# Maxima and sums over partitions: by products and VectorE instead of GpSimd's all-reduce; blocks of 128 queries instead of 64

## The chip, the cores and the metric

One core of one Trainium2 chip runs the whole program. The metric is device time in microseconds (us) from the start of the program to its end, as the median of several runs. Names of engines: TensorE (PE in the rows; PEld is its weight load), VectorE (DVE), ScalarE (ACT), GpSimd (POOL) and SyncE (SP), which issues the DMAs.

## What is computed

Two decoder layers over x of shape 2 x 512 x 128 (batch, tokens, channels), 16 heads of 8 channels. Each layer has three sublayers, each followed by a residual and a layer norm:

```python
x = layernorm(x + linear_attention(x))          # layer 0: sigmoid features, no softmax
x = layernorm(x + cross_attention(x, ctx))      # softmax over 32 context keys, with masks
x = layernorm(x + ffn_uint8(x))                 # quantised by ONE maximum over the whole tensor
x = layernorm(x + causal_attention(x))          # layer 1: softmax over 512 keys
x = layernorm(x + cross_attention(x, ctx))
x = layernorm(x + ffn_ternary(x))               # weights scaled by mean |W| over the whole tensor
```

The parts around the change:

```python
def quant_act_uint8(x):                          # in layer 0's feed-forward, on x and on h
    s = maximum(max(x), 1e-8) / 255.0            # max over all 2*512*128 (or *512) elements
    return clip(round(x / s), 0, 255) * s
h = relu(quant(x) @ quant(w1).T + b1)
y = quant(h) @ quant(w2).T + b2                  # b2 is rounded to multiples of s_h * s_w

def cross(q, k, v):                              # 16 heads, 512 queries, 32 keys
    p = exp(scores - rowmax); out = (p @ v) / p.sum(keys)

w_scale = clip(mean(abs(W)), 1e-5)               # ternary weights of layer 1, W1 and W2
```

## The kernel before, in words

The program is written by hand, one instruction stream per engine, ordered by semaphores; nothing plans it. The order of the calls in each engine's stream is the order of work. Everything after the first loads stays in SBUF, apart from a bounce through HBM ahead of the causal attention. Tokens are tiled into 8 tiles of 128; batch b has the tiles 4b to 4b+3. Most stages run batch 0, then batch 1, so that one batch's work on one engine covers the other's.

**Cross attention** (`cross(l, n)` in the TensorE, ScalarE and VectorE streams; n is 0 for layer 0 and 1 for layer 1). Heads are handled in four groups of four (`GROUPS`), so a row of 128 is 4 heads x 32 keys. TensorE makes scores by token (L1119, mask L1122), VectorE takes the maxima over keys (L752) and splits them into bf16 parts (L761, L762), TensorE transposes them (L1129), ScalarE copies them (L568), TensorE makes the scores by key with the maxima subtracted (L1137, L1140, L1142), and ScalarE exponentiates (L573) into PT. Then, per batch: `weigh(b)` makes the unnormalised output (L1150) and, with one-hot weights `gather`, the sums over keys (L1155): QB blocks of 512/QB queries, each block for four head groups, landing in PSUM as 128 rows (4 groups x 8 blocks x 4 heads) by 64 columns. VectorE clamps them (L771, first attention only) and takes reciprocals (L773); `spread_sums(b)` brings them back to channels x queries by QB products with `spread` (L1163); VectorE multiplies (L776); `project_out(b)` is L1092 and the residual L744. An f32 product is two instructions in the rows, a transpose is one. The order on TensorE is weigh(0), spread_sums(0), weigh(1), project_out(0), spread_sums(1), project_out(1).

**Ternary weights.** VectorE sums |W| per partition (`ternary_sums`, L791, after `block_values(0)`, ahead of `cross(1, 0)`), GpSimd adds over partitions by `partition_all_reduce` (L489), VectorE makes the scales (`ternary_scales`, L798, L799, also ahead of `cross(1, 0)`), and GpSimd rounds the weights (`integers`, L473 to L477). TensorE transposes all rounded weights after `cross(1, 0)` (L1255).

**First feed-forward.** VectorE takes the maximum of x per partition (L901 for batch 0, L905 for batch 1, L906 joins them), GpSimd's all-reduce (L497) gives the maximum over all partitions, VectorE makes the scale (L908, L909) and the integers of x (L911, L913). TensorE multiplies (L1273), ScalarE applies relu (L632), VectorE takes maxima (L926, L928), GpSimd all-reduces again (L499), VectorE makes the scale of h (L930, L931, semaphore `h_scales`). Behind `h_scales` three engines go on at once: VectorE scales and rounds batch 0 of h (L937, L941) and rounds batch 1 (L946), which ScalarE scaled (L638); TensorE multiplies (L1279); GpSimd makes the rounded bias and adds it to x (L503 to L507, then L509 once a batch, into XB). The residual (L952, L954) needs the product and XB.

**Layer norm.** VectorE statistics (L721, L724, L729), GpSimd takes the power −1/2 (L456) and the bias (L459), ScalarE applies it to batch 0 (L538), VectorE to batch 1 (L735). GpSimd adds the next bias (L465).

Of the kernel before, what the change touches and what calls it, by code (L numbers as in the profile page):

```python
# [20 lines left out]
AX = mybir.AxisListType  # L21
RMAX = bass.bass_isa.ReduceOp.max
RADD = bass.bass_isa.ReduceOp.add
# [3 lines left out]
P = 128  # L27
# [14 lines left out]
QB = 8  # L42
# [34 lines left out]
def constants():  # L77
# [24 lines left out]
    put("gather", np.arange(GROUP)[None, None, :] == 4 * m + p[:, None, None] // S2)  # L102
# [60 lines left out]
def build(nc, x, xT, wT, cols, rows, consts, ctxT, w1, w2, g1, g2, m0, m1, out):  # L163
    ctx = ExitStack()
    with ctx:
# [120 lines left out]
        gall = sb("gall", [P, 2])  # L286
# [112 lines left out]
        def _(pool):  # L399
# [87 lines left out]
            for n in range(2):  # L487
                pool.wait_ge(sem("gabs_ready"), n + 1)
                nc.gpsimd.partition_all_reduce(gall[:, n:n + 1], gsum[:, n:n + 1], P, RADD).then_inc(sem("gall_ready"), 1)  # L489
# [5 lines left out]

            pool.wait_ge(sem("xmax_ready"), 1)
            nc.gpsimd.partition_all_reduce(fall[:, 0:1], fs[:, 0:1], P, RMAX).then_inc(sem("xall_ready"), 1)  # L497
            pool.wait_ge(sem("hmax_ready"), 1)
            nc.gpsimd.partition_all_reduce(fall[:, 1:2], fs[:, 1:2], P, RMAX).then_inc(sem("hall_ready"), 1)  # L499

# [205 lines left out]
        def _(dve):  # L706
# [40 lines left out]
            def cross(l, n):  # L747
                if n == 0:
                    dve.wait_ge(sem("ns_cleared"), 1)
                for b in range(B):  # L750
# [12 lines left out]
                    else:  # L763
                        step(nc.vector.tensor_copy(high, m))
                        nc.vector.tensor_tensor(low, m, high, ALU.subtract).then_inc(sem("xm_split"), 1)
                for b in range(B):
# [6 lines left out]
                    nc.vector.reciprocal(xz[:, b, :], total).then_inc(sem("xz_ready"), 1)  # L773
                    dve.wait_ge(sem("xz_psum"), B * n + b + 1)
# [19 lines left out]
            def ternary_scales():  # L794

                for n, g in enumerate(("g1n", "g2n")):
                    dve.wait_ge(sem("gall_ready"), n + 1)
                    step(nc.vector.tensor_scalar(ws[:, 5 + n:6 + n], gall[:, n:n + 1], 1.0 / (F * D), 1e-5, ALU.mult, ALU.max))  # L798
                    nc.vector.reciprocal(winv[:, 5 + n:6 + n], ws[:, 5 + n:6 + n]).then_inc(sem(g + "_scaled"), 1)  # L799
# [88 lines left out]
            for b in range(B):  # L888
# [8 lines left out]
            ternary_sums()  # L897
            ternary_scales()
            cross(1, 0)
            layer_norm(1, attn_residual(1, 1),  # L900
                       lambda: nc.vector.tensor_reduce(fs[:, 2:3], X[0][:, batch(0), :], AX.XY, ALU.max))  # L901
# [3 lines left out]
            step(nc.vector.tensor_reduce(fs[:, 3:4], X[0][:, batch(1), :], AX.XY, ALU.max))  # L905
            nc.vector.tensor_tensor(fs[:, 0:1], fs[:, 2:3], fs[:, 3:4], ALU.max).then_inc(sem("xmax_ready"), 1)  # L906
# [578 lines left out]
```

## Time and profile before

| | us |
|---|---|
| three runs | 309.3, 307.53, 307.45 |
| median | 307.53 |
| profiled execution | 305.21 |
| its span | 303.4 |
| TensorE matmul busy | 199.6 (66%) |
| TensorE weight load busy | 127.7 (42%) |
| VectorE busy | 179.6 (59%) |
| ScalarE busy | 121.2 (40%) |
| GpSimd busy | 67.8 (22%) |

The span runs from the first to the last instruction of the profiled execution; its own time is 1.8 us longer. Times in rows count from the span's start. TensorE's granted clock was 0.77 of 2.4 GHz on average.

### The profile page before, as it was taken

The page shows a single profiled execution, that of the slowest core. Times are in us where ns is not written, and L with a number is a line of the kernel's source. Part 1 is how long each engine was busy: PE and PEld are TensorE (multiplying, and loading weights), DVE is VectorE, ACT ScalarE, POOL GpSimd, SP SyncE. Part 2 cuts the span into 40 slices and gives each one's busy share as a digit, 9 for nine tenths or more (in the row PEclk, how much of TensorE's full clock was granted, in tenths as well). Part 3 has the DMA queues.
Part 4 walks back from the last instruction along what each step waited for, and adds up shares of the span by engine and source line. Part 5 has one row for each costly group of instructions (what it writes and reads, how often), then busy time and mean ns, then how long its engine had stood idle before and what let it go on. Part 6 is the DMA issues. An engine that isn't in the chain of part 4 may idle for free.

```text
span 303.4 us, 5525 instructions
## 1 busy us (share of the span) xinstructions
PE 199.6 (66%) x2264; PEld 127.7 (42%) x2266; DVE 179.6 (59%) x451; ACT 121.2 (40%) x182; POOL 67.8 (22%) x110
## 2 busy tenths in 40 slices
PE   3994793967842140735999999998973979503650
PEld 1484792534730040423555455554451535501440
DVE  0397477471375937557957686673026331688894
ACT  0530412145043701440266676666742224026652
POOL 6159364117020034400101110011005000140002
PEclk9985578599885755695589999999998559955555
DMA  7990000000000000279690000000000000000002
GB/s 186 410 222 3 0 1 0 2 0 2 2 1 1 1 0 0 74 217 197 216 132 0 2 2 2 3 2 2 2 1 0 2 0 4 0 0 1 0 2 69
DMA packets 11737, 13.38 MB, mean 44 GB/s; under 512 B 1088, under 2 KB 10816, under 8 KB 11584
## 3 DMA queue, kind: packets, MB, share of 16 engines
q1 hardware_dynamic: 11712, 13.03, 16.6%
q8 instruction: 18, 0.29, 0.4%
q14 instruction: 7, 0.06, 0.1%
HBM read 9.36 MB, written 3.67 MB: 43 GB/s over the span
## 4 chain that ended last, share of the span: by engine, by line
PE 40%; DVE 33%; issue 9%; ACT 6%; DMA 5%; POOL 4%; SPq 1%; another core or an unknown queue 0%; POOLq 0%; DVEq 0%; ACTq 0%
PE ps L1378 7%; DVE negm L981 3%; DMA KU<-bounceK 3%; PE ps L1353 3%; PE ps L1163 2%; PE ps L1230 2%; ACT X L538 2%; POOL rstd L456 2%; DVE stats L721 2%; DVE negm L983 2%; PE ps L1311 2%; PE ps L1137 2%; PE ps L1357 2%; PE ps L1324 2%; DVE hmax L926 2%
## 5 line engine op out<-in xcount | busy, mean ns | idle before, releaser
L456 POOL TENSOR_TENSOR rstd<-varp,half 128x4 f32<-128x4 f32 x12 | 12.3, 1023 | 93.1 <-DVE varp L729 93.1
L668 ACT ACTIVATE HH<-ps 128x1024 f32<-128x1024 f32 x20 | 20.5, 1025 | 14.9 <-PE ps L1311 14.9
L1324 PE MATMUL ps<-KU,QS 48*128 48x512 bf16 (+3 forms) x128 | 20.7, 346 | 7.7 <-DMA KU<-bounceK 7.5
L668 ACT ACTIVATE KU<-ps 128x1024 f32<-128x1024 f32 x20 | 20.3, 1026 | 12.8 <-PE ps L1311 12.8
L1105 PE MATMUL ps<-K,X 128*128 128x128 f32 x32 | 7.5, 376 | 24.3 <-ACT X L538 23.1
L538 ACT ACTIVATE X<-RES,nbias,rstd 128x128 f32<-128x128 f32 x24 | 9.9, 482 | 32.4 <-POOL nbias L459 32.4
L1353 PE MATMUL ps<-QS,KU 48*128 48x512 bf16 (+3 forms) x128 | 20.1, 311 | 3.7 <-DVE negm L981 2.5
L981 DVE TENSOR_REDUCE negm<-ps 128x2 f32<-128x1024 f32 x16 | 18.9, 1220 | 6.0 <-PE ps L1311 6.0
L1357 PE MATMUL ps<-NST,pickB 64*128 64x512 bf16 (+3 forms) x128 | 19.8, 310 | 0.0
L520 POOL CAST NS<-negm 128x16 bf16<-128x16 f32 x8 | 1.6, 198 | 74.9 <-issue 51.0
L1105 PEld LDWEIGHTS ps<-K,X 128*128 128x128 f32 x32 | 5.0, 190 | 28.1 <-ACT X L538 19.0
L1311 PE MATMUL ps<-causalB,halvesB 64*128 64x128 bf16 (+1 forms) x256 | 16.3, 225 | 0.0
L983 DVE TENSOR_REDUCE negm<-ps 128x2 f32<-128x768 f32 x16 | 15.2, 952 | 1.7 <-PE ps L1311 1.7
L1311 PE MATMUL ps<-causalTB,halvesB 64*128 64x64 bf16 (+1 forms) x256 | 15.6, 206 | 0.0
L1311 PEld LDWEIGHTS ps<-causalB,halvesB 64*128 64x128 bf16 x256 | 13.6, 107 | 4.5 <-issue 1.9
L1311 PEld LDWEIGHTS ps<-causalTB,halvesB 64*128 64x128 bf16 x256 | 12.3, 97 | 7.2 <-issue 1.4
L995 DVE RECIPROCAL rz<-ps 128x16 f32<-128x16 f32 x8 | 2.1, 258 | 21.2 <-PE ps L1389 21.2
L1378 PE MATMUL ps<-KU,VA 128*32 128x256 f32 (+3 forms) x128 | 13.0, 442 | 1.2 <-ACT KU L668 1.2
L1378 PE MATMUL ps<-HH,VA 128*32 128x512 f32 (+3 forms) x128 | 13.3, 445 | 0.7 <-ACT KU L668 0.7
L752 DVE TENSOR_REDUCE xneg<-ps 128x64 f32<-128x2048 f32 x4 | 9.2, 2290 | 7.7 <-PE ps L1122 7.7
L986 DVE TENSOR_REDUCE negm<-ps 128x4 f32<-128x1024 f32 x8 | 9.8, 1222 | 6.5 <-PE ps L1311 6.5
L1324 PEld LDWEIGHTS ps<-KU,QS 48*128 48x128 bf16 x128 | 7.0, 103 | 14.3 <-issue 13.0
(244 smaller groups left out, 507.7 us busy)
## 6 DMA issues: line engine op xcount, KB each, us to landing
K<-in_consts SPq DMA_DIRECT2D x1, 1284.0 KB, 12.0
QS<-bounceQ SPq DMA_DIRECT2D x4, 288.0 KB, 6.4
KU<-bounceK SPq DMA_DIRECT2D x4, 288.0 KB, 6.9
W<-in_wT SPq DMA_DIRECT2D x1, 832.0 KB, 8.3
bounceQ<-scratch SPq DMA_DIRECT2D x2, 384.0 KB, 5.6
bounceK<-scratch SPq DMA_DIRECT2D x2, 384.0 KB, 5.7
R<-in_rows SPq DMA_DIRECT2D x1, 704.0 KB, 8.7
XTQ<-in_xT SPq DMA_DIRECT2D x1, 512.0 KB, 3.8
```

The costliest lines, as they stand in the source:

```text
L456: power = nc.gpsimd.tensor_tensor(rstd[:, sl], varp[:, sl], half[:, sl], ALU.pow)
L538: last = nc.scalar.activation(X[(l + 1) % 2][:, t, :], RES[:, t, :], ACT.Identity, bias=nbias[:, t:t + 1], scale=rstd[:, t:t + 1])
L668: nc.scalar.activation(probabilities(m), banks(place2(m)).rearrange("p a b -> p (a b)"), ACT.Exp, scale=SCALE).then_inc(sem("aexp_ready"), 1)
L981: last = nc.vector.tensor_reduce(negm[:, t0 + 3, h:h + 2], s, AX.X, ALU.max, negate=True)
L983: nc.vector.tensor_reduce(negm[:, t0 + 2, h:h + 2], s[:, :, 0:3 * P], AX.X, ALU.max, negate=True)
L986: last = nc.vector.tensor_reduce(negm[:, t0 + 1, h:h + QUAD].rearrange("p (r u) -> p u r", u=2), s.rearrange("p u (r k) -> p u r k", r=2), ...
L1105: last = nc.tensor.transpose(first_bank(l, b)[:, tile(i)], X[l % 2][:, b * TB + i, :], k("ident"))
L1311: last = mm(o[:, at], halvesB[half, a, :], rows[half, a, at], start=False, stop=True, skip_group_check=True)
L1324: mm(s[:, u, at:at + P * (i + 1)], QS[rows, pair, tile(t0 + i)], KS[rows, pair, t0 * P:(t0 + i + 1) * P], start=True, stop=True)
L1353: mm(s[:, u, at:at + P * (TB - i)], KS[rows, pair, tile(t0 + i)], QS[rows, pair, (t0 + i) * P:(t0 + TB) * P], start=True, stop=False)
L1357: mm(s[:, u, at:at + P * (TB - i)], pickB[rows, pair % 2, :], NST[rows, g % 2, i * P:S], start=False, stop=True)
L1378: last = mm(bank(6)[EW * j:EW * (j + 1), i * P:S], VA[:, b * TB + i, g * QUAD % H + j, :], p[:, c:c + P * (TB - i)], start=(i == 0), stop= ...
```

## The change

The maxima are now laid out along the free dimension by a product: the per-partition column, broadcast to a 128 x 128 stationary operand, times the identity gives 128 rows that each hold all 128 values, and VectorE reduces along them. The ternary sums are a product with a matrix of ones, which leaves the total in every partition. `QB` goes from 8 to 4; the tables `gather` and `spread` in the constants follow it and get shorter. The sums and scales of the ternary weights move into `cross(1, 0)` of VectorE.

```diff
-QB = 8
+QB = 4
...
-    put("gather", np.arange(GROUP)[None, None, :] == 4 * m + p[:, None, None] // S2)
+    put("gather", np.arange(GROUP)[None, None, :] % (GROUPS * QB) == 4 * m + p[:, None, None] // S2)
...
-            for n in range(2):
-                pool.wait_ge(sem("gabs_ready"), n + 1)
-                nc.gpsimd.partition_all_reduce(gall[:, n:n + 1], gsum[:, n:n + 1], P, RADD).then_inc(sem("gall_ready"), 1)
...
-            pool.wait_ge(sem("xmax_ready"), 1)
-            nc.gpsimd.partition_all_reduce(fall[:, 0:1], fs[:, 0:1], P, RMAX).then_inc(sem("xall_ready"), 1)
-            pool.wait_ge(sem("hmax_ready"), 1)
-            nc.gpsimd.partition_all_reduce(fall[:, 1:2], fs[:, 1:2], P, RMAX).then_inc(sem("hall_ready"), 1)
...
+                if n == 0:
+                    ternary_sums()
                 for b in range(B):
                     dve.wait_ge(sem("xo_psum"), B * n + b + 1)
...
                     nc.vector.reciprocal(xz[:, b, :], total).then_inc(sem("xz_ready"), 1)
+                    if n == 0 and b == 0:
+                        ternary_scales()
                     dve.wait_ge(sem("xz_psum"), B * n + b + 1)
...
-                    dve.wait_ge(sem("gall_ready"), n + 1)
-                    step(nc.vector.tensor_scalar(ws[:, 5 + n:6 + n], gall[:, n:n + 1], 1.0 / (F * D), 1e-5, ALU.mult, ALU.max))
+                    step(nc.vector.tensor_scalar(ws[:, 5 + n:6 + n], ps[:, 1, S // 2 + n:S // 2 + n + 1], 1.0 / (F * D), 1e-5, ALU.mult, ALU.max))
...
-            ternary_sums()
-            ternary_scales()
             cross(1, 0)
             layer_norm(1, attn_residual(1, 1),
-                       lambda: nc.vector.tensor_reduce(fs[:, 2:3], X[0][:, batch(0), :], AX.XY, ALU.max))
+                       lambda: nc.vector.tensor_reduce(fs[:, 2:3], X[0][:, batch(0), :], AX.XY, ALU.max).then_inc(sem("xmax_ready"), 1))
...
-            step(nc.vector.tensor_reduce(fs[:, 3:4], X[0][:, batch(1), :], AX.XY, ALU.max))
-            nc.vector.tensor_tensor(fs[:, 0:1], fs[:, 2:3], fs[:, 3:4], ALU.max).then_inc(sem("xmax_ready"), 1)
-            dve.wait_ge(sem("xall_ready"), 1)
+            nc.vector.tensor_reduce(fs[:, 3:4], X[0][:, batch(1), :], AX.XY, ALU.max).then_inc(sem("xmax_ready"), 1)
+            dve.wait_ge(sem("xall_psum"), 1)
+            step(nc.vector.tensor_reduce(fall[:, 0:1], ps[:, 7, 0:B * P], AX.X, ALU.max))
...
-            dve.wait_ge(sem("hall_ready"), 1)
+            dve.wait_ge(sem("hall_psum"), 1)
+            step(nc.vector.tensor_reduce(fall[:, 1:2], ps[:, 5, 0:P], AX.X, ALU.max))
...
+                    if n == 0 and b == 0:
+                        pe.wait_ge(sem("gabs_ready"), 2)
+                        last = mm(ps[:, 1, S // 2:S // 2 + 2], ones[:, :], gsum[:, :], start=True, stop=True)
                     last.then_inc(sem("xo_psum"), 1)
...
             transpose_x(2, 0)
             transpose_x(2, 1)
 
+            def spread(dst, column):
+
+                return mm(dst, column.to_broadcast([P, P]), k("ident"), start=True, stop=True)
+
+            for b in range(B):
+                pe.wait_ge(sem("xmax_ready"), b + 1)
+                last = spread(ps[:, 7, tile(b)], fs[:, 2 + b:3 + b])
+            last.then_inc(sem("xall_psum"), 1)
...
                 mm(bank(n % 4), WQT["w1n"][:, tile(j)], XQT[:, b * S:(b + 1) * S], start=True, stop=True).then_inc(sem("fh_psum"), 1)
+            pe.wait_ge(sem("hmax_ready"), 1)
+            spread(ps[:, 5, 0:P], fs[:, 1:2]).then_inc(sem("hall_psum"), 1)
```

## Rows read from the trace of the kernel before

**Rows 1.** The chain of waits in order: start us, us, what

```profile
90.49 3.32 issue
...
94.22 0.16 DVE fs L908
...
104.11 0.17 DVE fs L931
...
104.33 6.28 issue
```

**Rows 2.** GpSimd's timeline: start, us, line, operation, count [idle before it]

```profile
60.77 0.78 POOL L489 PARTITION_ALL_REDUCE gall<-gsum  x2 [5.66 <-issue]
...
93.81 0.38 POOL L497 PARTITION_ALL_REDUCE fall<-fs  x1 [5.94 <-issue]
103.54 0.35 POOL L499 PARTITION_ALL_REDUCE fall<-fs  x1 [9.36 <-DVE fs L928]
110.60 0.61 POOL L503 TENSOR_SCALAR irow<-iwrow,fs 128x128 f32<-128x128 f32 x1 [6.71 <-issue]
```

**Rows 3.** The timeline of TensorE and VectorE in the first cross attention

```profile
59.08 0.33 PE L1122 MATMUL ps<-repB,MB 32*128 32x128 bf16 x4
...
63.52 0.23 PE L1122 MATMUL ps<-repB,MB 32*128 32x128 bf16 x4
...
64.69 0.40 PE L1129 MATMUL ps<-identB,NS 128*128 128x128 bf16 x4 [0.93 <-DVE NS L762]
...
72.44 0.23 DVE L771 TENSOR_SCALAR rowsum<-ps 128x64 f32<-128x64 f32 x1 [5.12 <-PE ps L1155]
```

**Rows 4.** The chain of waits: sums of a cross attention, reciprocals

```profile
72.70 0.56 DVE xz L773
...
97.27 0.95 DVE iwrow L922
...
252.85 0.94 PE ps L1155 x64
...
254.42 2.00 PE ps L1163 x16
...
258.31 1.09 PE ps L1092 x8
```

**Rows 5.** Timeline: small products at half clock; the page's group of 1024-column reductions

```profile
27.61 1.01 PE L1224 MATMUL ps<-ones,OT 128*128 128x1 f32 x4 [3.57 <-DVE OT L853]
...
89.62 1.12 PE L1105 MATMUL ps<-K,X 128*128 128x128 f32 x4 [1.08 <-DVE X L735]
...
90.53 0.64 PE L1264 MATMUL ps<-K,ws 128*128 128x128 f32 x2
...
L981 DVE TENSOR_REDUCE negm<-ps 128x2 f32<-128x1024 f32 x16 | 18.9, 1220 | 6.0 <-PE ps L1311 6.0
```

**Rows 6.** Windows: stretch, its length, busy PE, PEld, DVE, ACT, POOL, granted clock, DMA

```profile
61.80:75.20 13.40, 9.28 (x176) 5.92 (x176) 6.16 (x9) 7.05 (x9) 5.51 (x6) 1.00 0.01 1
75.30:78.80 3.50, 3.50 (x74) 2.06 (x73) 0.69 (x1) 0.58 (x1) 0.00 (x0) 0.51 0.00 0
```

**Rows 7.** The timeline behind the scale of h: the product and the residual

```profile
107.51 3.60 PE L1279 MATMUL ps<-w2nt,KU 128*128 128x128 bf16 x32 [7.21 <-DVE KU L941]
...
115.21 0.69 DVE L952 TENSOR_TENSOR RES<-ps,srow 128x512 f32<-128x512 f32 x1 [6.41 <-POOL XB L509]
```

**Rows 8.** The timeline where VectorE and GpSimd run at the same time

```profile
20.10 0.77 DVE L848 TENSOR_TENSOR RES<-HH,den 128x512 f32<-128x512 f32 x1
...
51.47 1.34 DVE L735 TENSOR_SCALAR X<-RES,mv,rstd 128x128 f32<-128x128 f32 x1 [1.13 <-POOL rstd L456]
...
115.93 0.94 DVE L954 TENSOR_TENSOR RES<-RES,XB 128x512 f32<-128x512 f32 x1
...
118.55 1.06 POOL L456 TENSOR_TENSOR rstd<-varp,half 128x4 f32<-128x4 f32 x1 [2.22 <-DVE varp L729]
119.10 0.69 DVE L954 TENSOR_TENSOR RES<-RES,XB 128x512 f32<-128x512 f32 x1
```

More of the change, by code:

```diff
@@ L21 @@
 AX = mybir.AxisListType
-RMAX = bass.bass_isa.ReduceOp.max
-RADD = bass.bass_isa.ReduceOp.add
 B, S, D, H, S2, F = 2, 512, 128, 16, 32, 512
@@ L285, in build @@
         gsum = sb("gsum", [P, 2])
-        gall = sb("gall", [P, 2])
         fs = sb("fs", [P, 8])
```

## Prediction

> **What bounds the kernel now.** I read the chain of waits first, cut to the stretches that the diff touches. No engine fills it; it passes from engine to engine, so a change counts only where its instruction stands in the chain. In the chain the reader is to see three pieces marked "issue", time in which the engine waited for nothing that the profile shows: 4.11 us in front of the all-reduce at 60.77, then 3.32 and 6.28 us [rows 1]. GpSimd's timeline says what they are. Each of the four times that GpSimd passes from tensor operations to an all-reduce or back, it starts nothing for a while: 5.66, 5.94 and 6.71 us in the rows, and 7.71 us at 69.26; an all-reduce itself takes 0.35 to 0.39 us, and the one at 103.54, with no change of kind ahead of it, starts 0.09 us after its input [rows 2]. The kernel pays for changing GpSimd's kind of work, not for the reductions. The change takes all four changes away.
>
> **Entry of the first cross attention.** VectorE's maximum over the scores starts at 61.85, behind the all-reduce and the scales; its scores were complete at 59.41 (59.08 + 0.33) [rows 3]. Now it may start at 59.45 and its split is done by 62.2. But TensorE takes the transposes of the maxima only behind batch 1's scores, which end at 63.75 (63.52 + 0.23) whatever VectorE does, since they hang on a projection and a ScalarE copy. So the transposes move from 64.69 to about 63.8: −0.9, not −2.4. What is late next is TensorE's own queue. The two absolute sums (gsum, 1.27 us together) go behind the splits, where VectorE is idle for 5.12 us [rows 3]: 0.
>
> **Sums of the cross attentions.** The gather keeps its columns: 8 blocks x 64 queries = 4 blocks x 128. It ran 0.94 us at full clock [rows 4] and 1.71 at half (at 77.12), which scales with the clock as column-bound work does, and has half the instructions now: 0 (the most it could save is some 0.1). The spread goes from 8 products (16 instructions) of 64 columns, 2.00 us, to 4 products (8 instructions) of 128 columns with 128x128 weights, the form of the output projection: 1.09 us for 8 [rows 4]. Per instruction 0.125 against 0.136 us: the count sets the price. −0.91. Against it, the reciprocal has 128 columns instead of 64: 0.95 instead of 0.55, +0.40, and the clamp in front of it (first attention only) +0.07, an estimate (64 columns more of PSUM at the 1.05 ns a column of the reductions below) [rows 4, 5].
> For batch 0 all of this is in the chain. Batch 1's reciprocal lies beside project_out(0), 1.09 us: 0.04 + 0.97 fits in the second attention; in the first, with the clamp (0.30) and the gaps, it ends about 1.35 us after the gather, +0.25. Batch 1's spread is in the chain for 1.84 and 1.75 us, becoming 1.09 [rows 4].
> Second attention: +0.40 − 0.91 − 0.66 = −1.17.
> First attention: the new product of the ternary sums, two instructions ahead of the signal, +0.25 (0.125 each; between 0.1 and 0.5, four such instructions having taken 1.01 at half clock [rows 5]); then +0.47 − 0.91 + 0.25 − 0.75, together −0.69. The four small scale operations (0.65 us, 61.20 to 61.85) now lie behind batch 0's reciprocal, while VectorE waits 1.1 us for the spread: 0. GpSimd's integers of g1 and g2 then run from 72.3 to 78.5 (six operations that took 6.0 us from 69.26); their transposes come behind project_out(1), not before 80.4: hidden with 1.9 us to spare.
> Clock: the granted clock was at its upper level, 2.4 GHz, up to 75.2 and 0.51, that is 1.2 GHz, in 75.3 to 78.8, after a stretch in which TensorE had waited 0.9 us for VectorE and then run the spread; product and gather of batch 1 filled these 3.5 us, and took 0.99 + 0.89 in the second attention [rows 6]. So 1.6 us is at stake. Now idle, spread and products fall differently, and whether it drops is open: between 0 and −1.6, I take the middle, −0.8.
>
> **Maximum of x.** Before: last reduction ends at 90.30, the pair maximum at 90.49, and the scale starts at 94.22 [rows 1]. After: two products behind the transposes, whose end is 90.74 (89.62 + 1.12). The one product of this form (L1264) ended 0.43 later than they did, at half clock [rows 5]; two instructions at 0.27 are 0.55. So two products end at 91.8. VectorE then reduces 256 columns of PSUM: 768 take 0.95 and 1024 take 1.22, so 1.05 ns a column plus 0.15, 0.41 us [rows 5]. Scale at 92.3: −1.9 (−1.4 if a product costs twice this, −2.4 at full clock).
>
> **Maximum of the hidden layer.** Here the all-reduce was cheap: 0.47 us from 103.45 to 103.92 around its 0.35 [rows 2]. In its place a hand-over to TensorE, one product from standstill (half of 1.01, and a bit: 0.60), another hand-over, a reduction of 128 columns (0.28): 0.95. +0.48 (between +0.2 and +0.9).
>
> **The tail on GpSimd, the largest term.** Call h the end of the scales, 104.28 (104.11 + 0.17). The residual's first operation started at h + 10.93, and what ended its wait was GpSimd's XB [rows 1, 7]: GpSimd had been idle until h + 6.3 [rows 2], then needed 4.5 us for five 128-column operations and the first XB. With no 6.28 us ahead of it that chain is ready at about h + 4.6. Next late would be the product y(0): VectorE's eight operations end at h + 3.2, and half of the 3.60 us of TensorE follow, h + 5.1 [rows 7]. That would be −5.8. But the cover is gone: GpSimd's chain now runs at the same time as VectorE's scalings, which it never met before. Where they meet in this trace, one stops. A 128-column TENSOR_SCALAR of VectorE (L735) took 1.34 us when it started together with GpSimd's XB (1.27), against a median of 0.34 over its 24. Back to back operations don't shut GpSimd out either: pickX, issued at 19.58, ended at 20.33, between two L848 of VectorE, and the second L848 (20.10) took 0.77 instead of 0.68. So they take turns. For how long is one held? L954 (two inputs in SBUF) took 0.94 beside the end of XB, but 0.69 inside GpSimd's rstd of 1.06 us [rows 8]: GpSimd's fixed part does not hold VectorE, the streaming does. GpSimd's two-input operations are 0.45 for 128 columns (L504) and 1.26 for 512 (L509), so 0.27 and 1.08 of it stream; five short operations and two XB hold 5 x 0.27 + 2 x 1.08 = 3.5 us (the three scalar ones taken like the others, an estimate). VectorE's eight, 3.1 us, end at h + 6.6, y(0) at h + 8.4: −2.5. With whole operations held (0.61 + 0.45 + 0.68 + 0.61 + 0.45 + 2.48 = 5.3) it is h + 10.4: −0.5. Bounds −5.8 and −0.5; I take −2.5, as the rstd row is the only one that tells the two apart. XB(1) is then long done when L954 runs, which took 0.25 more beside it: −0.25 [rows 7, 8].
> The Trainium skill (SBUF — State Buffer, Who interferes with whom) speaks against this change: it calls the shared pair an exclusive lock held for the whole instruction, with the second to issue fully blocked. By it this term would be −0.5 rather than −2.5. The L735 row agrees with it, the rstd row does not.
>
> **Start.** The constants' second load is 1284 KB and loses a quarter; GpSimd's first casts wait for it until 18.20. They start up to 0.8 us earlier and then meet other VectorE operations: between −0.5 and +0.5, taken as 0.
>
> **Sum.** −0.9 − 0.69 − 1.17 − 0.8 − 1.9 + 0.48 − 2.5 − 0.25 = −7.7 us. Against the profiled execution (305.21 us, span 303.4) that is 297.5; it was 2.3 us quicker than the median of the runs, 307.53, so the median should be **299.8 us**.
>
> **The rivals.**
> (a) The two engines hardly disturb each other in the tail, and y(0) bounds: −5.8 for −2.5 gives 296.5. For it: GpSimd's steps leave gaps of 0.08 us and much of its short operations is fixed time. Against it: both XB stream 1.08 us each.
> (b) Whole operations are held (+2.0) and the clock falls in the first attention anyway (+0.8): 302.6. For it: L735; the reciprocals lengthen TensorE's wait to 1.3 us.
> (c) The larger block does not do what it is to do: if the spread is bound by columns like the gather, 0.91 + 0.75 + 0.91 + 0.66 = 3.2 stays, 303.0. Against it: 64 columns cost 0.125, 128 cost 0.136.
> (d) Slower: the longer wait for the reciprocal and the fewer instructions keep the clock at 1.2 GHz through the first attention. TensorE was busy 9.3 us of 61.8 to 75.2 at full clock [rows 6]; doubled, and without the −0.8, 299.8 + 9.3 + 0.8 = 309.9. It decides from about 7 us of such loss. Against it: the clock had risen before the changed instructions came, and the second attention held it with the same kind of wait.
>
> **How the numbers follow.** Forecast 0.56, (a) 0.17, (b) 0.20, (c) 0.05, (d) 0.02. With the tail's bounds, the clock, and a run-to-run spread such as 307.45 to 309.3, the range is 295.5 to 303.3. One per cent, about what can be told from no change, is 3.1 us: faster by more than that (under 304.4) 0.93, within it 0.05, slower 0.02.
>
> **What would show it.** No all-reduce, and no GpSimd idle piece of 5 to 8 us marked "issue" between 50 and 115. L1163 at 8 instructions, 1.1 us; reciprocals of 0.95. From the last reduction over x to the scale 2.0 us; from hmax to its scale 1.0. In the tail VectorE's 12 integer operations over more than their 4.5 us, and the residual waiting for TensorE, not GpSimd. I am wrong if the residual still waits for XB, if those 12 run unhindered, if the spread stays at 2 us, or if the causal self-attention, which the change leaves alone, gets longer or shorter by over 1 us.

## The result and the profile after

The changed kernel took 293.07 us (median of 4 runs, 290.9 to 294.88) beside 307.49 us for the kernel before: a ratio of 0.9523, 95% interval 0.9441 to 0.9606. That is 14.4 us, against 7.7 forecast, and under the low end of the range, 295.5. The profiled execution has a span of 291.9 us (293.7 us in all), against 303.4 (305.21).

The interval says less than it seems to. The comparison leaves out executions over 1.5% above a kernel's fastest one (in the second set of the changed kernel, below, four of six), and the changed kernel spreads more than that; so further down, means over all executions stand beside the ratios.

I cut both chains at the start of the first residual of each sublayer (RES, L744 and L952 before, L733 and L944 after; a piece of a chain starts where the one ahead of it ends, which can be 0.1 us behind the instruction's own start), and have the length of each stage in us:

| stage, from one first residual to the next | before | after | difference | forecast |
|---|---|---|---|---|
| start to linear attention's residual | 45.94 | 47.37 | +1.4 | 0 |
| first cross attention | 36.44 | 32.36 | −4.1 | −2.4 |
| first feed-forward | 32.83 | 27.99 | −4.8 | −3.9 |
| causal attention (and the norm ahead of it) | 111.30 | 112.62 | +1.3 | −0.25 |
| second cross attention | 35.27 | 29.93 | −5.3 | −1.2 |
| ternary feed-forward | 41.62 | 41.63 | 0.0 | 0 |

The stages add up to −11.5 us for the two profiled executions, 3.8 more than forecast; the medians differ by 14.4 because the profiled execution before was 2.3 us under its median and the one after 0.6 over it. Two things stand out: the second cross attention, of which the change touches only the last ten microseconds, gave most, and two stretches that it hardly touches, the start and the causal attention, got longer. The lines behind the table: first the chain of waits of the changed kernel around both maxima:

```profile
88.07 0.87 PE ps L1258 x4
...
88.96 0.44 DVE fall L898
...
89.42 0.17 DVE fs L899
...
98.50 0.17 DVE fs L919
...
98.72 0.81 PE ps L1258 x2
...
99.55 0.30 DVE fall L921
...
100.06 0.17 DVE fs L923
...
100.26 2.02 DVE HH L929 x4
102.28 0.02 issue
102.30 1.60 DVE KU L933 x4
103.90 2.19 DVE KU L938 x3
```

The 3.32 and 6.28 us of "issue" [rows 1] are gone. The scale of x starts 1.8 us behind the last reduction (which ended at 87.62), 3.9 before. The scale of h starts 1.20 us behind the end of its last maximum (98.67 to 99.87), 0.47 before; h is now 100.23. Then GpSimd's timeline and VectorE's and TensorE's behind h:

```profile
100.40 1.00 POOL L492 TENSOR_SCALAR irow<-iwrow,fs 128x128 f32<-128x128 f32 x1 [15.19 <-DVE fs L923]
101.48 0.50 POOL L493 TENSOR_TENSOR brow<-R,irow 128x128 f32<-128x128 f32 x1
102.07 0.80 POOL L494 TENSOR_SCALAR brow<-brow 128x128 f32<-128x128 f32 x1
102.97 1.08 POOL L495 TENSOR_SCALAR srow<-wrow,fs 128x128 f32<-128x128 f32 x1
...
103.82 3.89 DVE L938 TENSOR_SCALAR KU<-HH 128x512 bf16<-128x512 f32 x4
...
103.96 1.89 PE L1284 MATMUL ps<-w2nt,KU 128*128 128x128 bf16 x16 [4.45 <-DVE KU L933]
104.13 0.50 POOL L496 TENSOR_TENSOR brow<-brow,srow 128x128 f32<-128x128 f32 x1
104.71 2.72 POOL L498 TENSOR_TENSOR XB<-X,brow 128x512 f32<-128x512 f32 x2
107.64 0.68 DVE L944 TENSOR_TENSOR RES<-ps,srow 128x512 f32<-128x512 f32 x1
```

GpSimd begins at once, where it stood for 6.71 us [rows 2], and both engines slow each other: GpSimd's 128-column scalar operations take 1.00 and 1.08 us instead of 0.61, VectorE's last four integer operations 3.89 us, where they took 1.43 before. The two of these that met GpSimd's additions took 1.48 us each (104.83 to 106.32 and 106.24 to 107.72), the first two 0.50 and 0.67. The product of batch 0 is there at 105.85 (103.96 + 1.89, h + 5.6). The residual starts at 107.64, h + 7.4, with no idle time shown ahead of it: it waits for VectorE itself. Last, the chain of waits at the sums of the first cross attention, and from TensorE's timeline the transposes of the maxima at its entry:

```profile
70.94 0.87 PE ps L1147 x32
71.82 0.33 PE ps L1151 x2
...
72.49 0.96 DVE xz L764
...
73.50 1.16 PE ps L1158 x8
74.66 0.99 PE ps L1142 x8
```
```profile
64.15 0.40 PE L1121 MATMUL ps<-identB,NS 128*128 128x128 bf16 x4
```

Gather, ternary product, reciprocal and spread have about the forecast prices (in brackets): 0.87 (0.94), 0.33 (0.25), 0.96 (0.95), 1.16 (1.09). The product and gather of batch 1 took 1.91 us (74.66 to 76.57) for 3.52 before: here the 1.6 us of the clock came in full, where the forecast had half of it. The transposes of the maxima come 16.8 us behind the stage's first residual, where they came 18.75 behind it before (64.69 − 45.94) [rows 3].

### The profile page after: what moved, and what is told of

The parts are those of the page before. It is cut to its first block, busy times and chain, and to the rows that moved or that the text cites. A ratio compares the mean times of both kernels' runs of the same rounds, so it can differ in the third digit from the quotient of the medians.

```text
span 291.9 us, 5210 instructions
## 1 busy us (share of the span) xinstructions
PE 194.4 (67%) x2112; PEld 123.9 (42%) x2114; DVE 185.5 (64%) x452; ACT 121.2 (42%) x182; POOL 67.8 (23%) x106
## 3 DMA queue, kind: packets, MB, share of 16 engines
q1 hardware_dynamic: 11712, 12.70, 17.7%
HBM read 9.03 MB, written 3.67 MB: 44 GB/s over the span
## 4 chain that ended last, share of the span: by engine, by line
PE 43%; DVE 35%; ACT 7%; DMA 5%; issue 4%; POOL 3%; SPq 1%; another core or an unknown queue 0%; POOLq 0%; DVEq 0%; ACTq 0%
PE ps L1383 7%; DVE negm L973 3%; DMA KU<-bounceK 3%; ACT X L527 3%; PE ps L1358 3%; PE ps L1225 2%; PE ps L1111 2%; PE ps L1097 2%; PE ps L1065 2%; POOL rstd L453 2%; DVE negm L975 2%; PE ps L1316 2%; PE ps L1362 2%; PE ps L1329 2%; DVE stats L710 2%
## 5 line engine op out<-in xcount | busy, mean ns | idle before, releaser
L657 ACT ACTIVATE HH<-ps 128x1024 f32<-128x1024 f32 x20 | 20.5, 1026 | 16.4 <-PE ps L1316 16.4
L973 DVE TENSOR_REDUCE negm<-ps 128x2 f32<-128x1024 f32 x16 | 18.9, 1219 | 6.4 <-PE ps L1316 6.4
L1097 PE MATMUL ps<-K,X 128*128 128x128 f32 x32 | 8.3, 411 | 17.4 <-ACT X L527 16.6
L1097 PEld LDWEIGHTS ps<-K,X 128*128 128x128 f32 x32 | 5.6, 209 | 21.3 <-ACT X L527 12.5
L1383 PE MATMUL ps<-HH,VA 128*32 128x512 f32 (+3 forms) x128 | 14.1, 470 | 0.7 <-ACT KU L657 0.7
```

The lines of the kernel that those rows point to most:

```text
L657: nc.scalar.activation(probabilities(m), banks(place2(m)).rearrange("p a b -> p (a b)"), ACT.Exp, scale=SCALE).then_inc(sem("aexp_ready"), 1)
L973: last = nc.vector.tensor_reduce(negm[:, t0 + 3, h:h + 2], s, AX.X, ALU.max, negate=True)
L1097: last = nc.tensor.transpose(first_bank(l, b)[:, tile(i)], X[l % 2][:, b * TB + i, :], k("ident"))
L1383: last = mm(bank(6)[EW * j:EW * (j + 1), i * P:S], VA[:, b * TB + i, g * QUAD % H + j, :], p[:, c:c + P * (TB - i)], start=(i == 0), stop= ...
```

## The experiments

**1. The same kernels again.** Two stages that the change hardly touches had moved by over 1 us, and the second attention by 4 more than forecast. So the first question was by how much one execution of a kernel differs from the next. As a measure of the clock I use the half-clock time, 2 x (1 − granted clock) x span: the time that TensorE would have spent at the lower of its two levels, 1.2 GHz.

> The changed kernel once more, nothing altered, for its spread from execution to execution and the clock of each. Theory A (a share of the gain over the forecast is the TensorE clock in stretches that the change leaves alone, and where it falls differs from execution to execution): this profile's clock pattern in the second cross attention differs from that of the first profile in where it falls, the median lies in 291 to 295 us, and over the executions the time rises by about 0.2 to 0.5 us for each us more of half-clock time, which is 2 x (1 - granted clock) x span. Theory B (the change itself holds the clock in the second cross attention): this profile has half clock for under 8 us of that attention's 26 us again, every time.

> The kernel before once more, nothing altered. Theory A: median 306 to 309 us, its half-clock time differs by up to 15 us between executions, and the second cross attention is not always at half clock for 16 us as it was in the first profile. Theory B: it is at half clock for 14 to 18 us of the second cross attention again, and its half-clock time lies above that of the changed kernel by 10 us in each execution.

Measured: the changed kernel had a median of 298.47 us (289.82 to 300.11, 6 runs on one chip), ratio 0.9556 (0.9491 to 0.9621), its profiled execution a span of 298.2; the kernel before 307.28, ratio to itself 1.0074 (1.0028 to 1.0121), so differences under some 0.7% are not to be read. Stage by stage, in these two new profiles, the feed-forward (28.00, 33.64) and the ternary part (41.41, 41.69) repeat within 1 us, but the cross attentions do not: the first 36.18 after and 38.68 before, the second 34.20 and 31.55. The windows over the second attention, in the columns of [rows 6], are of the kernel before, then of its second profile, then of the changed kernel and of its second profile:

```profile
226.50:261.80 35.30, 26.38 (x340) 16.76 (x339) 14.11 (x36) 10.03 (x16) 4.72 (x5) 0.76 0.01 1
```
```profile
229.60:261.10 31.50, 22.47 (x340) 15.04 (x338) 14.03 (x35) 10.03 (x16) 4.73 (x5) 0.89 0.01 2
```
```profile
220.30:250.30 30.00, 20.54 (x261) 12.78 (x259) 14.90 (x36) 10.03 (x16) 4.73 (x5) 0.89 0.00 1
```
```profile
222.60:256.80 34.20, 24.89 (x260) 14.77 (x259) 14.89 (x36) 10.03 (x16) 4.73 (x5) 0.75 0.00 1
```

The same instructions (x340, x261) and the same VectorE, ScalarE and GpSimd time; only the clock differs, 0.76 or 0.89, and the stage follows it by about 4 us, in both kernels. Theory B (the change holds the clock there) falls; A holds. Of the 5.3 us that this stage gave in the first pair of profiles, some 4 were the clock of the two executions compared.

**2. The two halves of the change.** The block size undone, and the block size alone:

```diff
-QB = 4
+QB = 8
```

> The change with blocks of 64 queries as before (QB = 8), the reductions as changed. By the terms read from the two profiles the larger blocks are worth 1.1 us in the second attention and 0.9 in the first: 2 us slower than the changed kernel, 295 us, ratio to the kernel before 0.958. Theory B, if it is the block size that holds the clock: 4 us more on top, about 299. If the larger blocks give nothing (the spread bound by its columns): 293.

> The kernel before with blocks of 128 queries alone, all three all-reduces kept. By the terms: 2 us faster than the kernel before, 305.5, ratio 0.993. Theory B with the block size as the cause: 6 us faster, 301.5. If the parts of the change add up, this gain and the gap of qb8 to the changed kernel agree within 1 us.

Measured: qb8 295.29 us, ratio 0.9693 (0.9652 to 0.9735), mean of 6 runs 296.7; qb4only 301.2, ratio 0.9872 (0.9822 to 0.9921), mean 302.2, where the kernel before had 306.0. By their stages, where the clock fell alike, the blocks of 128 are worth 0.8 us in the first attention (33.15 against 32.36) and 0.8 to 1.3 in the second (30.75 against 29.93; 31.55 against 30.21). So some 2 us in all, as the two expectations had it. The means do not agree within 1 us, as they should have: qb8 lies 1.8 us above the changed kernel, and qb4only 3.8 us under the kernel before. That is more than its stages account for, and lies within what the clock does.

**3. One all-reduce put back at a time.**

```diff
+            pool.wait_ge(sem("hmax_ready"), 1)
+            nc.gpsimd.partition_all_reduce(fall[:, 1:2], fs[:, 1:2], P, RMAX).then_inc(sem("hall_ready"), 1)
...
-            spread(ps[:, 5, 0:P], fs[:, 1:2]).then_inc(sem("hall_psum"), 1)
```

> The changed kernel with only the hidden layer's maximum by the all-reduce again. Theory W: GpSimd changes its kind of work while it would be idle, so the maximum itself is 0.7 us quicker than by product; behind it GpSimd stands 6.3 to 6.7 us before its first operation and the residual waits for XB again, at h + 10.9 instead of h + 7.5. Stage of the feed-forward 28.0 - 0.7 + 3.4 + 0.35 = 31.0 us. Rival (the tail is bound by VectorE's integers and their product and the all-reduce costs little): 27.5 to 28.5 us.

Measured: 296.93 us, ratio 0.9725 (0.9634 to 0.9815); feed-forward stage 31.20 us (31.0 expected). GpSimd's and VectorE's timeline in it:

```profile
98.64 0.38 POOL L493 PARTITION_ALL_REDUCE fall<-fs  x1 [13.57 <-DVE fs L924]
...
102.50 1.42 DVE L942 TENSOR_SCALAR KU<-HH 128x512 bf16<-128x512 f32 x4
...
106.18 0.61 POOL L497 TENSOR_SCALAR irow<-iwrow,fs 128x128 f32<-128x128 f32 x1 [7.15 <-issue]
...
110.78 0.69 DVE L948 TENSOR_TENSOR RES<-ps,srow 128x512 f32<-128x512 f32 x1 [6.86 <-POOL XB L503]
```

The all-reduce starts at once, since GpSimd's change to it fell into idle time. The change back costs 7.15 us, the residual waits for XB, and VectorE's four operations take 1.42 us while GpSimd stands. So the 3.2 us that the stage is longer are the hidden maximum's all-reduce alone, and they come from what follows it. On the whole kernel's time the three parts put back one at a time cannot be told apart: their means are 297.2 to 297.6 us of 3 runs each, against 294.9 for the changed kernel; the stages carry these readings.

> The changed kernel with only the maximum of x by the all-reduce again. From the end of the last reduction over x to the scale 3.9 us instead of 1.8; GpSimd's change back is then over before the scale of h is there. Theory W: feed-forward stage 28.0 + 2.1 = 30.1 us, tail as in the changed kernel. Rival (the change back is made only when GpSimd's next operation may start): 34 us or more.

Measured: 297.03 us, ratio 0.9711 (0.9621 to 0.9801). The all-reduce made the scale of x start 3.67 us behind the last reduction (90.49 to 94.16), 1.9 us more than the products. The stage was 28.98 us, only 1.0 over 27.99: GpSimd started its tail 0.3 us later against h, the operations met in another order, VectorE's last four took 1.85 us there, and the residual, waiting for XB again, started at h + 6.6 instead of h + 7.4. The rival is out (GpSimd's change back was over in time); that the tail stays the same is wrong too.

> The changed kernel with the ternary weights' sums by the all-reduce again, in their old place ahead of the first cross attention; both maxima by products. By the first two profiles, taken as the length of the stage from the first residual to the second: the scores' maximum again starts 0.9 us late, the product of the ternary sums (0.3 us) is gone, together +0.6 us on the changed kernel's 32.4 us where the clock falls alike (up to 4 us more or less where it doesn't); the feed-forward stage stays at 28.0 us. Theory W (a change of GpSimd's kind of work costs what it holds up, and the change back is hidden here under the attention). Rival (each change costs its 6 us wherever it stands): the stage grows by 3 us or more. Open beside it: whether the start up to the first residual returns from 47.4 to 46.0 us, as it was in all profiles with all-reduces.

Measured: 297.67 us, ratio 0.9728 (0.9651 to 0.9805), first stage 35.57 us, not 33.0, the feed-forward 28.01. The number fits the rival, its reason does not: the transposes of the maxima came 18.9 us behind the stage's residual (66.13 against 47.23), 2.1 us late and not 6, and behind them the clock fell. The start stayed at 47.2 us (46.8 in the second profile, below); it did not go back to 46.0 with the ternary all-reduce in place.

**4. The wait without the all-reduce.** All reductions by products, and VectorE kept busy for 2.85 us ahead of the scores' maximum:

```diff
                     dve.wait_ge(sem("xs_psum"), B * n + b + 1)
+                    if n == 0 and b == 0:
+                        for g in ("g1n", "g2n"):
+                            dve.wait_ge(sem(g + "_loaded"), 16)
+                        for i in range(4):
+                            step(nc.vector.tensor_reduce(hmax[:, i:i + 1], WN["g1n"][:, :], AX.X, ALU.max))
```

> The changed kernel, all reductions by products, with four needless reductions (0.7 us each) on VectorE between the arrival of batch 0's scores and their maximum in the first cross attention: a wait of TensorE for VectorE as long as the one that the all-reduce made, without any all-reduce. Theory E (that wait, not GpSimd, is what costs in this attention: 2.1 us itself, and TensorE's clock falls behind it because it stands still): transposes of the maxima 2 us later against the first residual, half clock for one more piece of 3.4 us or more between 64 and 76, first stage 35 to 36 us as with the all-reduce (35.6). Rival F (the clock behind it is chance): 34.4 us with the clock held, or no pattern.

> The kernel with the ternary sums by all-reduce a second time, nothing altered. Theory E: half clock again for a piece between 64 and 76, first stage 35 us or more. Rival F: no such piece, 34.2 us.

Measured: dve_wait 297.31 us, ratio 0.9703 (0.9619 to 0.9787), first stage 37.96 us; par_tern_again 35.91. Windows of dve_wait, of par_tern and of the changed kernel:

```profile
64.50:74.50 10.00, 8.29 (x50) 2.53 (x52) 3.41 (x5) 6.00 (x7) 0.00 (x0) 0.50 0.01 2
```
```profile
67.00:70.50 3.50, 3.30 (x20) 1.18 (x20) 1.70 (x3) 1.76 (x3) 0.62 (x1) 0.53 0.00 0
```
```profile
61.00:84.00 23.00, 15.82 (x220) 10.12 (x219) 14.80 (x39) 9.55 (x14) 6.85 (x8) 1.00 0.00 1
```

The wait costs what the all-reduce cost there, whoever makes it: 18.7 us from residual to transposes (64.15 − 45.49) against 16.8. But this holds only where the clock rises early. In after_again it stayed at half up to 71.4, and there the scores and the transposes of TensorE alone were as late, 19.0 us behind the residual at 47.43:

```profile
66.19 0.33 PE L1114 MATMUL ps<-repB,MB 32*128 32x128 bf16 x4
66.45 0.61 PE L1121 MATMUL ps<-identB,NS 128*128 128x128 bf16 x4
```

In all ten profiles without the wait, those of the later experiments with them, the transposes stand directly behind the scores of batch 1, and these end 16.1 to 19.1 us behind the residual, by the clock. par_tern_again is of this kind too, although it has the all-reduce: its scores ended at 19.1 us, and nothing was delayed further. In all six profiles of kernels that have such a wait or that all-reduce, half clock lies somewhere in 64 to 79 us. Of the ten without it six hold the full clock from 57 to 61 us (the changed kernel, qb8, par_h, the idle products, tail_dve, after_third) and four got it only at 70 to 72 (after_again, par_x, tail_pe, best). So theory E is right about the wait where the clock is up by then, and the clock leans that way, but F is not out: chance has a share.

**5. Idle products to hold the clock.**

```diff
+            def keep_warm(count):
+
+                for _ in range(count):
+                    last = mm(bank(7), identB[:, :], MB[:, 0, 0:S], start=True, stop=True)
+                return last
+
+            pe.wait_ge(sem("xk_ready"), 2)
+            pe.wait_ge(sem("masks_ready"), 1)
+            pe.wait_ge(sem("identB_ready"), 1)
+            keep_warm(22)
...
             attention_tail(3)
-
+            keep_warm(20)
```

> The changed kernel with 22 and 20 idle products of TensorE (bf16, 128 x 512, results unused) in the layer norm's wait ahead of the first and of the second cross attention. Theory A (the granted clock in these two attentions decides some 4 us each, and where it falls is chance): the clock is at its upper level from the first transposes on, the first attention's stage (first to second residual) is 28.5 to 30 us instead of 32.4 to 36, the second's 27 to 28.5 instead of 29.9, the median 285 to 289 us, and the executions lie within 3 us of each other. Rival (the clock is not what spreads the executions, or the idle products delay the transposes as much as they help): 292 us or more.

Measured: 291.07 us, ratio 0.9493 (0.9411 to 0.9576), mean 291.4 of 4 runs between 289.1 and 294.4. The first call stands ahead of the first cross attention, the second ahead of the second one. The window over its second attention:

```profile
218.90:246.90 28.00, 22.62 (x279) 13.27 (x279) 14.89 (x36) 9.93 (x16) 4.74 (x5) 1.00 0.00 1
```

There the theory holds: clock 1.00 throughout, 28.0 us instead of 29.9 or 34.2. In front of the first attention it failed: the clock still fell from 56 to 59, behind TensorE's next wait (1.60 us, up to 55.77), and the stage was 32.20, not 28.5 to 30. The median was 2 us above the 289 that the expectation allowed, and the executions lay 5.3 us apart, not 3.

**6. The tail.** First the bias added by TensorE:

```diff
+            pe.wait_ge(sem("brow_ready"), 1)
+            for b in range(B):
+                mm(bank(6 + b), ones[0:1, :], brow[0:1, :].unsqueeze(1).to_broadcast([1, TB, P]), start=True, stop=False)
...
```

> The changed kernel with the rounded bias added to the product by TensorE (one product with a row of ones, ahead of the integers) instead of by GpSimd to x; both 512-column additions of GpSimd are gone, and the residual adds x itself. Theory C (what binds the tail now is VectorE's last four integer operations, held up by GpSimd's two long additions: 3.89 us instead of 1.43): they take 1.5 to 2 us, the residual starts at h + 5.6 instead of h + 7.5, when the product of batch 0 is there, and the stage is 1.8 us shorter, 26.2 us; whole kernel about 291. Rival D (the product or the short operations of GpSimd bind): it starts at h + 7 or later and the stage stays within 0.5 us of 28.0.

Its timeline behind h, of TensorE and VectorE:

```profile
106.58 3.78 PE L1277 MATMUL ps<-brow,ones 1*128 1x512 f32 x4 [3.42 <-POOL brow L494]
107.48 1.50 DVE L934 TENSOR_SCALAR KU<-HH 128x512 bf16<-128x512 f32 x4
...
110.28 3.59 PE L1283 MATMUL ps<-w2nt,KU 128*128 128x128 bf16 x32
```

Measured: 296.39 us (289.68 to 297.82, 4 runs), stage 28.83. Half of theory C is there, 1.50 us instead of 3.89; but the added products took 3.78 us at half clock and held up the real one. The edit put a new delay where it was to take one away, so it gives no answer. So VectorE did it instead:

```diff
-            step(nc.gpsimd.tensor_tensor(brow[:, :], brow[:, :], srow[:, :], ALU.mult))
-            for b in range(B):
-                nc.gpsimd.tensor_tensor(XB[:, batch(b), :], X[0][:, batch(b), :], brow[:, :].unsqueeze(1).to_broadcast([P, TB, D]),
-                                        ALU.add).then_inc(sem("xbq_ready"), 1)
...
                 step(nc.vector.tensor_tensor(RES[:, batch(b), :], split(bank(6 + b), D),
+                                             brow[:, :].unsqueeze(1).to_broadcast([P, TB, D]), ALU.add))
+                step(nc.vector.tensor_tensor(RES[:, batch(b), :], RES[:, batch(b), :],
                                              srow[:, :].unsqueeze(1).to_broadcast([P, TB, D]), ALU.mult))
-                step(nc.vector.tensor_tensor(RES[:, batch(b), :], RES[:, batch(b), :], XB[:, batch(b), :], ALU.add))
+                step(nc.vector.tensor_tensor(RES[:, batch(b), :], RES[:, batch(b), :], X[0][:, batch(b), :], ALU.add))
```

> The changed kernel without GpSimd's two 512-column additions: VectorE adds the rounded bias to the product, multiplies by the scale, adds x (three operations of 0.7 us a batch in place of two), and TensorE has nothing more to do. Theory C as before (VectorE's last four integer operations, held up by those additions, bind the tail): they take 1.5 to 2 us instead of 3.9, the residual starts at h + 5.6 to 5.8 instead of 7.5, when the product is there, its statistics at h + 7.8 instead of 8.85. Rival D: the residual still starts after h + 7.

The same stretch in the timeline of tail_dve:

```profile
100.91 1.50 DVE L934 TENSOR_SCALAR KU<-HH 128x512 bf16<-128x512 f32 x4
101.05 3.60 PE L1282 MATMUL ps<-w2nt,KU 128*128 128x128 bf16 x32 [4.47 <-DVE KU L929]
102.97 0.69 DVE L940 TENSOR_TENSOR RES<-ps,brow 128x512 f32<-128x512 f32 x1 [0.56 <-PE ps L1282]
```

Measured: 295.35 us, ratio 0.9493 (0.9388 to 0.9599), mean 295.4 of 4 runs between 290.2 and 300.7. The stage is 26.01 us, 1.98 shorter, and the residual now waits for TensorE, 0.56 us, and starts at h + 5.7. C holds. On the whole kernel's time this does not show against the clock's spread.

**7. A third set, and both improvements together.**

> The changed kernel a third time, nothing altered. Theory A (the clock's place is chance from execution to execution; mean of the ten executions so far 295.0 us, half-clock time 118 to 145 us): mean 293 to 297 us, some executions near 290 and some near 299, the slow ones those with 135 us or more at half clock. Rival (the first set's 293.07 is the kernel's time and the second was disturbed): all six within 291 to 295 us.

> The changed kernel with both: the idle products in front of the cross attentions and VectorE's own bias addition in the tail. If the two add up: feed-forward stage 26.0 us, second attention's stage 28.0, median 1.9 us under the kernel with idle products alone (291.1), 288 to 290 us, ratio to the kernel before 0.945. If the shorter tail only moves work into a stretch of worse clock (the causal attention took 113.8 us behind it instead of 112.6): 290.5 or more.

Measured: after_third 293.94 us, ratio 0.9675 (0.9581 to 0.9768), mean of 6 runs 294.6, 292.2 to 298.6. That is wider than the rival's 291 to 295, and the two longest executions, 296.4 and 298.6, had 141 and 135 us of half-clock time, the four others 125 or 126: A holds. In its profile the second attention took 34.6 us, with 20.5 us of half-clock time. So two of the changed kernel's three profiles have that stage slow, which speaks once more against B. best 289.16 us, ratio 0.9496 (0.941 to 0.9582), mean of 7 runs 289.5. Its tail and its second attention came out as expected (stages 26.16 and 27.98), but its first attention took 35.85 us: there 22 idle products held the clock only to 58.0, and it stayed at half up to 71.6. So the two add up in their stages and in the median; whether they do in the whole time is not shown, since the means, 289.5 and 291.4, lie less than one standard deviation apart.

All executions together, the kernel before from the sets that ran beside these:

| kernel | runs | mean us | standard deviation | half-clock time us |
|---|---|---|---|---|
| before | 42 | 306.0 | 2.0 | 140 |
| changed | 16 | 294.9 | 3.3 | 130 |
| idle products | 4 | 291.4 | 2.3 | 117 |
| best | 7 | 289.5 | 2.7 | 108 |

Over the 16 executions of the changed kernel the time follows the half-clock time with a correlation of 0.92, 0.38 us each; over the 42 before, 0.61 and 0.22. The straight lines give 304.9 and 296.6 us at a half-clock time of 135 us: an estimate of 8.3 us between the kernels at equal clock (9.1 at 130 us, 7.4 at 140), with 11.1 between the means.

## Why the prediction was wrong

The direction held, and so did most of the mechanisms; the size was short, by 3.4 us against the means and 6.7 against the medians first compared. Without its clock term the forecast was −6.9, and at equal clock the runs give about −8.3. Point by point:

- **Clock, the step that failed most.** I priced it as "between 0 and −1.6, I take the middle, −0.8", from one stretch of 3.5 us in one profile, and took the second attention for one at full clock, going by its last ten microseconds. In the profile of before it stood at half clock for 17 us just ahead of them. A window that I had read before the forecast, and put no price on, shows it (0.73, columns of [rows 6]):

```profile
235.40:261.20 25.80, 22.65 (x326) 14.68 (x325) 7.26 (x10) 7.80 (x11) 0.04 (x1) 0.73 0.01 1
```

  What the runs show in its place: the clock's pattern differs from execution to execution of one kernel, is worth 4 us in each cross attention, and gives the changed kernel alone a range of 10 us. Means differ by 11.1 us, 8.3 of them at equal clock. The share of the other 2.8 that the change causes (shorter waits of TensorE, experiment 4) and the share that is plain shortening of stretches at half clock are not told apart here.
- **Entry of the first attention, mis-sized.** That TensorE's own queue would be late next was right: the transposes stand directly behind batch 1's scores. That these "end at 63.75 whatever VectorE does" was wrong as a fixed time: they hang on TensorE's clock, which rose 13.3 us behind the residual in the changed profile and 15.8 before. So the transposes moved by 2.0 us, not 0.9. Put back in two ways, the wait cost 2.1 and 1.9 us (par_tern, dve_wait), and nothing in par_tern_again. Where the clock rose late (four of the ten profiles with no such wait) the transposes came at 18.7 to 19.0 us, and this gain isn't there at all.
- **Tail, right mechanism, mis-sized.** −3.5 measured (h + 10.93 to h + 7.4) for −2.5. I let the two engines take strict turns with the streaming time held. In fact VectorE's first eight operations lost only 0.5 us (2.02 + 1.60 against 1.67 + 1.43, the rows of before below), GpSimd's short ones lost 1.1 (3.88 against 2.80), and the price fell on the last four, 3.89 us for 1.43, which I had not looked at since the product of batch 0 doesn't need them; but the residual stands behind them in VectorE's order. "The residual waiting for TensorE" was wrong for this reason. Whole operations held would have given −0.5: neither that bound nor the free −5.8 came. (The sum itself is 0.2 us uneven: the bounds take VectorE's eight operations to end at h + 3.2, the −2.5 at h + 3.1.) The smaller −0.25 came: L946, the second operation of the residual, took 0.69 us instead of 0.94.

```profile
104.31 1.67 DVE L937 TENSOR_SCALAR HH<-HH,fs 128x512 f32<-128x512 f32 x4
106.02 1.43 DVE L941 TENSOR_SCALAR KU<-HH 128x512 bf16<-128x512 f32 x4
107.37 1.43 DVE L946 TENSOR_SCALAR KU<-HH 128x512 bf16<-128x512 f32 x4
```

- **The rule of the Trainium skill.** Of what the Trainium skill says (SBUF — State Buffer, Who interferes with whom), blocking between the two engines is seen here; that the second to issue is blocked for the whole of the other's instruction is seen for the 512-column additions, in 3.89 us instead of 1.43, and not for GpSimd's short operations, beside which VectorE lost little.
- **Maximum of x, right.** −2.1 measured in the pair of profiles, −1.9 by the all-reduce put back, −1.9 forecast.
- **Maximum of h, mis-sized a little.** +0.73 for +0.48: the product from standstill took 0.81 and not 0.60; the reduction took 0.30, for 0.28.
- **Sums, right.** Second attention −1.1 for −1.17, by the stretch from weigh(0) to the end (251.85 to 261.78 before, 9.93 us; 241.42 to 250.27 after, 8.85 us; full clock in both). Against blocks of 64 the stages give 0.8 and 0.8 to 1.3.
- **Start, taken as 0, measured +1.4; open in part.** The first residual came at 45.4 to 46.8 us in six of the thirteen profiles of kernels with products, at 47.2 to 47.6 in six others and at 48.0 in best; the three with all three all-reduces lie at 45.8 to 46.2. It goes with the landing of the constants: GpSimd's first cast of them began at 17.7 to 18.2 us in all the early ones and in those three, and at 18.8 to 20.6 in the seven late ones (first the changed kernel, then after_third, the same program):

```profile
19.25 0.68 POOL L419 CAST halvesB<-K 128x256 bf16<-128x256 f32 x1 [5.53 <-DMA K<-in_consts]
```
```profile
17.94 0.40 POOL L419 CAST halvesB<-K 128x256 bf16<-128x256 f32 x1 [5.03 <-DMA K<-in_consts]
```

  Where it began late, GpSimd's first additions met VectorE (the second of its products ATT took 1.8 to 2.6 us, otherwise 0.9 to 1.8). The shorter table did not bring the constants earlier. Why they land late in one execution and not in another stays open.
- **Causal attention, taken as unchanged but for −0.25, measured +1.3.** This is one of the signs that the prediction named for being wrong, and it came. The stage took 112.5 to 113.8 us in eleven of the thirteen profiles of kernels with products, and 111.1 and 111.8 in the changed kernel's other two; in the three with all three all-reduces it took 110.8 to 111.4. So some of it is likely to come with the change. In the first pair it had 31.6 us of half-clock time for 28.4 before, but the two do not go together in every profile, and the cause stays open.
- **The signs.** Of the others, the end of the all-reduces and of GpSimd's long idle pieces, the spread of 1.16 us, and the 12 integer operations slowed to 7.5 us (2.02 + 1.60 + 3.89) came; the residual waiting for TensorE did not.
- **The rivals.** (a) at 296.5 is nearest to the means, but its mechanism, engines that hardly disturb each other, is refuted; it hit by the clock. (b), (c) and (d) did not come. No rival had a clock that gives back more than 1.6 us.

## What to carry to other kernels

Here each change of GpSimd between tensor operations and an all-reduce cost 5.7 to 7.7 us of its time, on the way in and on the way back. Count both sides, ask for each which wait covers it, and expect the freed engine to start at once beside whatever ran alone before. When two engines then block each other, follow the whole queue of the one that the chain passes through, also the operations whose result nobody in the chain needs. And where the time of single executions differs by more than the effect, read the clock of every stage of several profiles of both kernels before a stage of one pair is put down to the change.

## What the runs showed of the hardware

- Six executions of the changed kernel, unaltered, on one chip ranged from 289.8 to 300.1 us, with the granted clock between 0.757 and 0.795; identical instructions of the second attention of the kernel before took 31.5 or 35.3 us.
- GpSimd's scalar operations on 128 columns were stretched from 0.61 to 1.00 and 1.08 us beside VectorE's integer operations, while its 512-column additions went from 1.24 to 1.36 us and held VectorE (two operations of 1.48 us each, 0.42 undisturbed).
- An f32 product with one row of weights and 512 columns took 0.94 us an instruction at half clock (3.78 for 4, tail_pe); with 128 rows it was 1.04 (2.08 for 2, L1065 of after_again at 60.83), so the one row saves little.
- 20 products whose results nobody used, in a wait of TensorE, made the following stage 2 us shorter (27.98 us in both profiles, 29.5 to 34.6 in the ten of such kernels without them); 22 ahead of the first attention did not hold the clock through it (stages 32.20 and 35.85).
